# Front phase of a two-layer transformer kernel: gate products with fixed gate weights in four column groups, one transpose back per chunk, and half of the normalising on GpSimd

## The chip, the cores and the metric

The kernel runs on one core of one Trainium2 chip, as one launch. The metric is the device time of that launch in microseconds (us). Three runs of the kernel before gave 3704.92, 3708.88 and 3708.99 us; the median, 3708.88 us, is the time before.

## The reference

The whole program is two residual layers over 4096 tokens of 256 features. Only the first steps matter here; the layer norm, its transpose, the gate scores and the head weights are what the first phase of the kernel (the "front") makes.

```python
x = L0_attn_x                                   # (1, 4096, 256)
xn = _layernorm(x, axis=-1)                     # (x - mean) / sqrt(var + 1e-5)
x = x + attention(xn, W_down, tokeys, toqueries, tovalues, W_unify, b_unify) \
      + experts(xn, wg, bg, w1, b1, w2, b2, gamma, beta)
...
# in experts():  16 experts, top 2 of them per token
scores = jax.nn.softmax(x @ wg + bg, axis=-1)   # wg: (256, 16)
# in attention(): 16 heads of 16 features, one 16 x 16 matrix per head
xd = (x @ W_down).reshape(b, t, 16, 16)
keys = jnp.einsum('bthk,hik->bthi', xd, tokeys) * scale
```

All of it is float32. The second layer (a convolution, a scan, a gated MLP and eight experts) is untouched.

## The kernel before

The program is a row of phases (front, select, ffn0, attention, unify, router, mlp, experts). Each phase is a block with one instruction stream per engine, ordered by semaphores, and a barrier of all engines closes it (its instructions show as L90). So a phase ends when its last engine is done, and the next one starts about half a microsecond later.

The front (`front_phase`, lines 123 to 279) works through the tokens in `NCH` = 8 chunks of 512 tokens, that is `TC` = 4 tiles of 128 tokens by 256 features. For chunk n:

- SyncE loads it (`load`, L152) into one of four buffers `XS`; from chunk 4 on a load waits until the chunk that had the buffer is normalised.
- VectorE takes mean and variance (`statistics`: four bn_stats L239, four bn_aggr L242, the variance plus epsilon L245), ScalarE the square root (`root`, L213), VectorE the reciprocal (L250) and then four tensor_scalar of 128 x 256, (x - mean) * rstd, into `XN` (`normalise`, L252; the profile calls this tile "residual").
- TensorE turns the eight 128 x 128 blocks (`turn`, L179: the data is the loaded operand, the identity streams), ScalarE copies the two 128 x 512 results into `XNT` (`copy`, L218; "xn_t").
- TensorE multiplies with the gate weights (`gate`, L190). Here the token block of 128 columns is the loaded operand and the 16 gate columns stream: 4 tiles x 2 halves of the features = 8 matmuls, each of which the profile shows as two weight loads and two matmul records.
- VectorE adds the gate bias and writes the scores (`scores`, L257).

The order is written out by hand for each engine. TensorE does `turn(n)` and then `gate(n - 1)`. VectorE does `statistics(n + 1)`, `normalise(n)`, `scores(n - 2)`. Between chunk 0 and chunk 1 there is a one-time piece: VectorE spreads the head weights into six block-diagonal 128 x 128 tiles `BLK` (L268), TensorE transposes them (L200) into the two PSUM tiles `GP` that the gates use later, and ScalarE copies them to `BD` (L225). GpSimd has nothing to do in this phase. SyncE's queue also carries the weights: the three head weights ahead of chunk 1, and gate weights, gate bias, 512 KB of constants and `W_down` ahead of chunks 2 and 3.

The next phase (select) starts with VectorE work on the scores (L562) and TensorE products of `XNT` with `W_down` (L439).

Of the kernel before, what the change touches and what calls it, by code (L numbers as in the profile page):

```python
# [122 lines left out]
def front_phase(nc, x, w_down, head_weights, wg, bg, consts, CST, WD, BD, XN, XNT, SC, links):  # L123

    NB = 4
    with Phase(nc, "front") as ph:
# [9 lines left out]
        GP = [ph.ps(f"gate{k}") for k in range(2)]  # L136

# [4 lines left out]
        g_ready, g_copied = ph.sem("gate_ready"), ph.sem("gate_copied")  # L142
        blk_ready, bd_ready, bd_copied = (ph.sem("blocks_ready"), ph.sem("block_transposes_ready"),
# [4 lines left out]
        def _(sp):  # L148
# [7 lines left out]
            for n, w in enumerate(head_weights):  # L156
                sp.dma_start(HW[:, n, :, :], w.rearrange("(m h) i k -> (h i) m k", m=KC)).then_inc(w_in, 16)
# [3 lines left out]
            sp.dma_start(CST[:, RESET:EXPAND], consts[:, RESET:EXPAND]).then_inc(late_in, 16)  # L161
            sp.dma_start(WD[:, :, :], w_down.rearrange("(k p) n -> p k n", p=P)).then_inc(late_in, 16)
            load(2)
            load(3)
            for n in range(NB, NCH):
                sp.wait_ge(xg_ready, (n - NB + 1) * TC)
                load(n)

        @block.tensor
        def _(pe):  # L170
            ident = CST[:, IDENT:IDENT + P]

            def turn(n):
                pe.wait_ge(xg_ready, (n + 1) * TC)
# [19 lines left out]
            pe.wait_ge(w_in, 64)  # L194
            turn(0)
            for n in range(3 * KC):
                pe.wait_ge(blk_ready, n + 1)
                if n >= 2:
                    pe.wait_ge(bd_copied, n - 1)
                nc.tensor.transpose(GP[n % 2][:, 0:P], BLK[:, n, :], ident).then_inc(bd_ready, 1)  # L200
            pe.wait_ge(late_in, 64)
            for n in range(1, NCH):
                turn(n)
                if n == 1:
                    pe.wait_ge(bd_copied, 3 * KC)
                gate(n - 1)
            gate(NCH - 1)

        @block.scalar
        def _(act):  # L210
# [8 lines left out]

            root(0)  # L220
            root(1)
            copy(0)
            for n in range(3 * KC):
                act.wait_ge(bd_ready, n + 1)
# [2279 lines left out]
```

## Time and profile before

| What | Value |
|---|---|
| median of three runs | 3708.88 us (3704.92 to 3708.99) |
| span of the profiled execution | 3708.1 us, 0.8 us under the median; its own time outside the profiler is not given apart from the three runs |
| front phase in that span | 0.7 to 56.7 us (1.5% of the span) |
| TensorE busy in 12.8 to 56.7 us | 42.35 of 43.90 us |
| VectorE, ScalarE, GpSimd busy there | 24.40, 11.30, 0.00 us |
| one chunk of the front in its steady part | 5.01 us |

A profile is one execution. The timeline gives each instruction or merged group with its start and length; the windows give the busy time of each engine in a stretch; the waits say who waited for whom; the lines view groups instructions by source line and shape. A busy TensorE is one with a matmul between its recorded start and its modelled end, so the steps from one start to the next are the safer measure of its pace.

### The profile page before, as it was taken

Reading aid. Unit: us, or ns where it says so; the run is one execution under the profiler, and the core shown is the slowest. Engines: PE = TensorE matmul, PEld = TensorE weight load, DVE = VectorE, ACT = ScalarE, POOL = GpSimd, SP = SyncE. Lnnn points to the kernel's source line nnn. Section 1 sums busy time; section 2 is a strip of 40 time slices with the busy share of each in tenths; the row PEclk is TensorE's granted clock in tenths of the full one; section 3 lists DMA queues with packets and bytes.
Section 4 is the critical chain, followed back from the end, with each engine's and each line's share of the span. In section 5 each row is a group of like instructions: output and inputs, shape, how many; then the busy total and the mean of one; then the engine's idle time right before and its main releaser. Section 6 shows DMA issues by size and latency. Waiting matters only on the chain. (4 is left out here: it accounts for less than half of the span.)

```text
span 3708.1 us, 77955 instructions
## 1 busy us (share of the span) xinstructions
PE 3608.8 (97%) x31342; PEld 2065.1 (56%) x31342; DVE 3199.3 (86%) x4508; ACT 2643.1 (71%) x4950; POOL 367.6 (10%) x329
## 2 busy tenths in 40 slices
PE   7899999999999999999999999999998989999998
PEld 6587544444444444444444444444445668888887
DVE  6656899999999999999999999999975757766664
ACT  2455699888888898888989888989896442223332
POOL 0133100000000000000000000000002203403323
PEclk9899999999999999999999999999999999999999
DMA  4920322022022022112112202211012000122332
GB/s 133 256 41 18 113 21 29 4 30 26 7 23 33 6 21 24 19 9 30 24 7 26 27 6 24 33 7 7 4 31 84 34 2 27 56 97 63 82 85 39
DMA packets 297388, 149.13 MB, mean 40 GB/s; under 512 B 216097, under 2 KB 275559, under 8 KB 294480
## 3 DMA queue, kind: packets, MB, share of 16 engines
q1 hardware_dynamic: 284752, 133.61, 19.5%
q0 software_dynamic: 12288, 10.70, 1.7%
q8 instruction: 240, 3.93, 0.4%
q14 instruction: 108, 0.88, 0.1%
HBM read 86.44 MB, written 63.83 MB: 41 GB/s over the span
## 5 line engine op out<-in xcount | busy, mean ns | idle before, releaser
L1236 ACT ACTIVATE probs<-attention_scores_t_sums 128x512 f32<-128x512 f32 x4096 | 2142.4, 597 | 244.5 <-PE attention_scores_t_sums L1161 241.4
L1161 PE MATMUL attention_scores_t_sums<-q_operand,k_operand 50*128 50x512 f32 x2048 | 703.1, 443 | 7.9 <-ACTq L1251 6.1
L1155 PE MATMUL attention_scores_q_sums<-attention_k_operand,attention_q_operand 48*128 48x512 f32 x2048 | 701.2, 439 | 0.3
L1161 PE MATMUL attention_scores_t_sums<-attention_q_operand,attention_k_operand 50*128 50x512 f32 x2048 | 700.2, 443 | 0.0
L1155 PE MATMUL attention_scores_q_sums<-k_operand,q_operand 48*128 48x512 f32 x1952 | 669.9, 440 | 0.2
L1273 DVE TENSOR_REDUCE max_parts<-attention_scores_q_sums 128x1 f32<-128x512 f32 x1008 | 640.0, 672 | 1.1 <-PE attention_scores_q_sums L1155 1.1
L1273 DVE TENSOR_REDUCE attention_max_parts<-attention_scores_q_sums 128x1 f32<-128x512 f32 x992 | 630.0, 672 | 0.0
L1266 DVE TENSOR_REDUCE max_parts<-attention_scores_q_sums 128x2 f32<-128x1024 f32 x504 | 606.8, 1204 | 5.1 <-PE attention_scores_q_sums L1155 5.0
L1171 PE MATMUL attention_o_psum_sums<-probs,v_heads 128*32 128x256 f32 x8192 | 602.1, 388 | 0.0
L1171 PE MATMUL attention_o_psum_sums<-probs,attention_v_heads 128*32 128x256 f32 x8192 | 600.6, 388 | 0.0
L1266 DVE TENSOR_REDUCE attention_max_parts<-attention_scores_q_sums 128x2 f32<-128x1024 f32 x496 | 598.1, 1206 | 0.9 <-PE attention_scores_q_sums L1155 0.6
L1155 PEld LDWEIGHTS attention_scores_q_sums<-attention_k_operand,attention_q_operand 48*128 48x128 f32 x2048 | 320.0, 184 | 390.7 <-issue 119.3
L1155 PEld LDWEIGHTS attention_scores_q_sums<-k_operand,q_operand 48*128 48x128 f32 x1952 | 306.6, 185 | 370.4 <-issue 114.4
L1161 PEld LDWEIGHTS attention_scores_t_sums<-attention_q_operand,attention_k_operand 50*128 50x128 f32 x2048 | 335.1, 184 | 19.6 <-ACT probs L1236 17.5
L1161 PEld LDWEIGHTS attention_scores_t_sums<-q_operand,k_operand 50*128 50x128 f32 x2048 | 337.3, 184 | 10.9 <-ACTq L1251 6.3
L1171 PEld LDWEIGHTS attention_o_psum_sums<-probs,v_heads 128*32 128x32 f32 x8192 | 187.5, 108 | 276.4 <-issue 148.5
L1171 PEld LDWEIGHTS attention_o_psum_sums<-probs,attention_v_heads 128*32 128x32 f32 x8192 | 187.7, 108 | 274.3 <-issue 142.5
L1130 POOL TENSOR_TENSOR attention_neg_max_split<-attention_neg_max,attention_zero 128x8 fp32r<-128x8 f32 x63 | 12.7, 201 | 2310.3 <-DVE attention_neg_max L1280 2310.3
L2007 ACT ACTIVATE mlp_silu<-mlp_gate_sums,mlp_b_gate 128x512 f32<-128x512 f32 x64 | 44.2, 690 | 197.0 <-PE mlp_gate_sums L119 192.8
L119 PE MATMUL experts_out_sums<-experts_w_low,experts_hidden_high 128*128 128x256 f32 x512 | 144.9, 283 | 0.0
L119 PE MATMUL experts_out_sums<-experts_w_high,experts_hidden_high 128*128 128x256 f32 x512 | 143.7, 281 | 0.0
L119 PE MATMUL experts_out_sums<-experts_w_high,experts_hidden_low 128*128 128x256 f32 x512 | 143.7, 281 | 0.0
(331 smaller groups left out, 4674.8 us busy)
## 6 DMA issues: line engine op xcount, KB each, us to landing
expert_rows<-attention_empty_rows SPq DMA_DIRECT2D x16, 516.0 KB, 6.1
v_scratch<-value_chunk SPq DMA_DIRECT2D x16, 512.0 KB, 5.4
w_whole<-in_L_ffn_ew SPq DMA_DIRECT2D x8, 1024.0 KB, 6.7
experts_w_whole<-in_L_ffn_ew SPq DMA_DIRECT2D x8, 1024.0 KB, 5.5
q_operand<-q_scratch SPq DMA_DIRECT2D x24, 256.0 KB, 4.8
k_operand<-k_scratch SPq DMA_DIRECT2D x24, 256.0 KB, 6.4
attention_q_operand<-q_scratch SPq DMA_DIRECT2D x24, 256.0 KB, 4.8
attention_k_operand<-k_scratch SPq DMA_DIRECT2D x24, 256.0 KB, 6.6
```

Of the source, the lines that this page charges most:

```text
L119: mm = nc.tensor.matmul(out, lhs[l], rhs[r], start=first and n == 0, stop=last and n == 2)
L1130: nc.gpsimd.tensor_tensor(MS[par][:, :, 0, :], NEG[:, :, :], ZERO[:, :, :], ALU.add).then_inc(msplit, 1)
L1155: nc.tensor.matmul(SA[:, (2 * h + j) * CH:(2 * h + j + 1) * CH], QOP[b][64 * h:64 * h + ROWS, qt * P:(qt + 1) * P], KOP[b][64 * h:64 * h + ...
L1161: nc.tensor.matmul(ST[bank_n][:, :], KOP[b][64 * h:64 * h + ROWS + 2, kt * P:(kt + 1) * P], QOP[b][64 * h:64 * h + ROWS + 2, c * CH:(c + 1 ...
L1171: mm = nc.tensor.matmul(OP[64 * h + 32 * side:64 * h + 32 * side + 32, :], VH[b][:, 2 * u + j, h, :], PR[:, u % 4 * 4 + 2 * (1 - h) + j, s ...
L1236: nc.scalar.activation(PR[:, tile, :], ST[bank_n][:, :], ACT.Exp).then_inc(st_free, 1)
L1266: nc.vector.tensor_reduce(MPART[par][:, 0, u // 4, first:first + 2], SA[:, 0:2 * CH].rearrange("p (j k) -> p j k", j=2), AX.X, ALU.max).th ...
L1273: nc.vector.tensor_reduce(MPART[par][:, 1, u // 4, first + j:first + j + 1], SA[:, (2 + j) * CH:(3 + j) * CH], AX.X, ALU.max).then_inc(sa_ ...
L2007: nc.scalar.activation(G[m % 2], GP[m % 2][:, :], ACT.Silu, bias=BG[:, m:m + 1])\
```

## The change

Four things are changed, all in `front_phase`; the rest of the program is the same, with line numbers 56 higher.

1. `gate` swaps its operands: the 128 x 16 gate weights are loaded and 128 token columns stream. Each of the four token tiles j goes to its own group of 32 array columns, and so to PSUM partitions 32j to 32j + 15. ScalarE copies the result, experts by tokens, to `GS` (`by_expert`), TensorE transposes it back with one 128 x 128 transpose per chunk (`flip`) into `FP`, and `scores` reads `FP`, one chunk later than before.
2. `normalise` keeps two of the four tensor_scalar on VectorE; GpSimd does the other two. `turn(n)`, the reuse of the `XS` buffers and VectorE's `statistics(n + 1)` wait for GpSimd too (`xp_ready`).
3. The block-diagonal tiles are made on GpSimd, one per chunk ahead of chunks 2 to 7, transposed one per chunk (`block_diagonal`) into a PSUM tile of their own and copied one per chunk.
4. SyncE loads chunk 1 ahead of the head weights, and `W_down` and the 512 KB of constants last. VectorE normalises chunk 0 ahead of the statistics of chunk 1, and clears the two `GP` tiles once.

```diff
+        FP, BP = ph.ps("gate_by_token"), ph.ps("block_diagonal")
+        GS = [ph.sb(f"gate_by_expert{k}", [P, P]) for k in range(2)]
+        SHARED = TC // 2
...
             load(0)
             sp.dma_start(CST[:, 0:RESET], consts[:, 0:RESET]).then_inc(w_in, 16)
-            for n, w in enumerate(head_weights):
-                sp.dma_start(HW[:, n, :, :], w.rearrange("(m h) i k -> (h i) m k", m=KC)).then_inc(w_in, 16)
             load(1)
             sp.dma_start(WG[:, :, :], wg.rearrange("(k p) n -> p k n", p=P)).then_inc(late_in, 16)
             sp.dma_start(BG[:, :], bg.rearrange("(a n) -> a n", a=1).to_broadcast([P, E0])).then_inc(late_in, 16)
-            sp.dma_start(CST[:, RESET:EXPAND], consts[:, RESET:EXPAND]).then_inc(late_in, 16)
-            sp.dma_start(WD[:, :, :], w_down.rearrange("(k p) n -> p k n", p=P)).then_inc(late_in, 16)
+            for n, w in enumerate(head_weights):
+                sp.dma_start(HW[:, n, :, :], w.rearrange("(m h) i k -> (h i) m k", m=KC)).then_inc(late_in, 16)
             load(2)
             load(3)
             for n in range(NB, NCH):
-                sp.wait_ge(xg_ready, (n - NB + 1) * TC)
+                sp.wait_ge(xg_ready, (n - NB + 1) * (TC - SHARED))
+                sp.wait_ge(xp_ready, (n - NB + 1) * SHARED)
                 load(n)
+            sp.dma_start(WD[:, :, :], w_down.rearrange("(k p) n -> p k n", p=P)).then_inc(links.inputs, 16)
+            sp.dma_start(CST[:, RESET:EXPAND], consts[:, RESET:EXPAND]).then_inc(links.inputs, 16)
+            sp.wait_ge(links.inputs, REST)
+
+        @block.gpsimd
+        def _(pool):
+            def normalise(n):
+                k = n % 2
+                pool.wait_ge(xg_ready, n * (TC - SHARED) + 1)
+                for j in range(TC - SHARED, TC):
+                    nc.gpsimd.tensor_scalar(XN[:, n * TC + j, :], XS[n % NB][:, j, :], MV[k][:, j, 0:1],
+                                            RSTD[k][:, j:j + 1], ALU.subtract, ALU.mult).then_inc(xp_ready, 1)
+
+            for n in range(2):
+                normalise(n)
+            pool.wait_ge(w_in, 16)
+            pool.wait_ge(late_in, 80)
...
+            for n in range(2, NCH):
+                m = n - 2
+                dense = HW[:, m // KC, m % KC, :].unsqueeze(1).to_broadcast([P, 8, D])
+                nc.gpsimd.tensor_tensor(BLK[:, m, :].rearrange("p (h k) -> p h k", k=D), dense, diag, ALU.mult)\
+                    .then_inc(blk_ready, 1)
+                normalise(n)
...
             def gate(n):
                 pe.wait_ge(xt_ready, (n + 1) * KC)
                 if n >= 2:
-                    pe.wait_ge(g_copied, n - 1)
-                for j in range(TC):
-                    for q in range(KC):
+                    pe.wait_ge(gs_ready, n - 1)
+                for q in range(KC):
+                    for j in range(TC):
                         t = n * CH + j * P
-                        mm = nc.tensor.matmul(GP[n % 2][:, j * E0:(j + 1) * E0], XNT[:, q, t:t + P], WG[:, q, :],
+                        mm = nc.tensor.matmul(GP[n % 2][32 * j:32 * j + E0, 0:P], WG[:, q, :], XNT[:, q, t:t + P],
                                               start=(q == 0), stop=(q == KC - 1))
-                mm.then_inc(g_ready, 1)
+                mm.then_inc(bd_ready, 1)
+
+            def flip(n):
+                pe.wait_ge(gs_ready, n + 1)
+                if n:
+                    pe.wait_ge(f_used, n)
+                nc.tensor.transpose(FP[:, 0:P], GS[n % 2][:, :], ident).then_inc(bd_ready, 1)
...
             for n in range(1, NCH):
                 turn(n)
-                if n == 1:
-                    pe.wait_ge(bd_copied, 3 * KC)
+                if n >= 2:
+                    flip(n - 2)
+                    block_diagonal(n - 2)
                 gate(n - 1)
+            flip(NCH - 2)
             gate(NCH - 1)
+            flip(NCH - 1)
...
+            def by_expert(n):
+                act.wait_ge(bd_ready, gated(n))
+                if n >= 2:
+                    act.wait_ge(bd_ready, flipped(n - 2))
+                nc.scalar.copy(GS[n % 2][:, :], GP[n % 2][:, 0:P]).then_inc(gs_ready, 1)
...
             for n in range(1, NCH):
                 if n + 1 < NCH:
                     root(n + 1)
                 copy(n)
+                if n >= 2:
+                    block_diagonal(n - 2)
+                by_expert(n - 1)
+            by_expert(NCH - 1)
...
             statistics(0)
+            normalise(0)
             statistics(1)
-            normalise(0)
...
             for n in range(1, NCH):
                 if n + 1 < NCH:
+                    dve.wait_ge(xp_ready, n * SHARED)
                     statistics(n + 1)
                 normalise(n)
-                if n >= 2:
-                    scores(n - 2)
-            scores(NCH - 2)
-            scores(NCH - 1)
+                if n >= 3:
+                    scores(n - 3)
+            for n in range(NCH - 3, NCH):
+                scores(n)
```

How the instructions stand on TensorE, from the steady part of the front; the names are those of the profile (transposed_0 and _1 are the two halves of the features), and in brackets the semaphores that a row waits for. Before:

```order
L179 MATMUL front_transposed_0_sums<-constants,residual 128x128 [waits front_xn_t_ready,front_xn_ready]
L179 MATMUL front_transposed_0_sums<-constants,residual 128x128 x3
L179 MATMUL front_transposed_1_sums<-constants,residual 128x128 x4
L190 MATMUL front_gate_sums<-front_w_gate,xn_t 128x16 [waits front_xn_t_ready]
L190 MATMUL front_gate_sums<-front_w_gate,xn_t 128x16 x7
```

and now, from the turn of a later chunk to the gates of the one before it:

```order
L217 MATMUL front_transposed_0_sums<-constants,residual 128x128 [waits front_xn_t_ready,front_xn_ready_by_pool,front_xn_ready]
L217 MATMUL front_transposed_0_sums<-constants,residual 128x128 x3
L217 MATMUL front_transposed_1_sums<-constants,residual 128x128 x4
L236 MATMUL front_gate_by_token_sums<-constants,front_gate_by_expert 128x128 [waits front_gate_by_token_used,front_gate_by_expert_ready]
L242 MATMUL front_block_diagonal_sums<-constants,front_block_diagonal 128x128 [waits front_block_transposes_copied,front_blocks_ready]
L228 MATMUL front_gate_sums<-xn_t,front_w_gate 16x128 [waits front_gate_by_expert_ready,front_xn_t_ready]
L228 MATMUL front_gate_sums<-xn_t,front_w_gate 16x128 x7
```

The eight gate matmuls have their operands exchanged; two transposes per chunk, each with waits of its own, have come in ahead of them, and the turn waits for GpSimd as well.

How they stand on VectorE for one chunk of the steady part. Before:

```order
L239 BN_STATS front_stats<-front_x_chunk 128x6 [waits front_x_in3]
L239 BN_STATS front_stats<-front_x_chunk 128x6 x3
L242 BN_AGGR front_mean_var<-front_stats 128x2 [waits vector_chain]
L242 BN_AGGR front_mean_var<-front_stats 128x2 x3
L245 TENSOR_SCALAR front_variance<-front_mean_var 128x4 [waits vector_chain]
L250 RECIPROCAL front_rstd<-front_deviation 128x4 [waits front_deviation_ready]
L252 TENSOR_SCALAR residual<-front_x_chunk,front_mean_var,front_rstd 128x256 [waits vector_chain]
L252 TENSOR_SCALAR residual<-front_x_chunk,front_mean_var,front_rstd 128x256 x3
L257 TENSOR_TENSOR gate_scores<-front_gate_sums,front_b_gate 128x4x16 [waits front_gate_ready]
```

and now:

```order
L298 BN_STATS front_stats<-front_x_chunk 128x6 [waits front_x_in0,front_xn_ready_by_pool]
L298 BN_STATS front_stats<-front_x_chunk 128x6 x3
L301 BN_AGGR front_mean_var<-front_stats 128x2 [waits vector_chain]
L301 BN_AGGR front_mean_var<-front_stats 128x2 x3
L304 TENSOR_SCALAR front_variance<-front_mean_var 128x4 [waits vector_chain]
L309 RECIPROCAL front_rstd<-front_deviation 128x4 [waits front_deviation_ready]
L311 TENSOR_SCALAR residual<-front_x_chunk,front_mean_var,front_rstd 128x256 [waits vector_chain]
L311 TENSOR_SCALAR residual<-front_x_chunk,front_mean_var,front_rstd 128x256
L316 TENSOR_TENSOR gate_scores<-front_gate_by_token_sums,front_b_gate 128x4x16 [waits front_gates_and_transposes_ready]
```

Two tensor_scalar have left the chunk, and the statistics carry a wait for GpSimd that was not there.

On GpSimd, whose stream in this phase was empty, there now stands (the first rows; the last two repeat for chunks 3 to 7):

```order
L185 UNCONDITIONAL_BRANCH [waits barrier_Pool_Activation_PE_DVE_SP_gather]
L191 ISA
L191 TENSOR_SCALAR residual<-front_x_chunk,front_mean_var,front_rstd 128x256 [waits front_xn_ready]
L191 TENSOR_SCALAR residual<-front_x_chunk,front_mean_var,front_rstd 128x256
L202 TENSOR_TENSOR front_block_diagonal<-front_head_weights,constants 128x128 [waits front_late_weights_in,front_weights_in]
```

Its work for a chunk begins when VectorE's first tensor_scalar of that chunk is done. The row "ISA" is what the profile calls MODIFY_POOL_CONFIG; in the kernel before it stood in the select phase, ahead of the first tensor_tensor (L432).

## Rows read from the trace of the kernel before

**Rows 1.** The page: span of the execution.

```profile
span 3708.1 us, 77955 instructions
```

**Rows 2.** Windows: busy us of each engine, clock, DMA share, GB/s; front, then one chunk.

```profile
12.80:56.70 43.90, 42.35 (x198) 41.29 (x198) 24.40 (x103) 11.30 (x28) 0.00 (x0) 1.00 0.19 56
...
27.27:32.29 5.02, 5.02 (x26) 5.02 (x27) 3.54 (x15) 1.28 (x3) 0.00 (x0) 1.00 0.34 104
```

**Rows 3.** Timeline of TensorE's weight loads over one chunk: start, length, engine, line, tiles.

```profile
22.26 1.76 PEld L179 LDWEIGHTS front_transposed_sums<-constants,residual 128*128 128x128 f32 x8
24.00 3.54 PEld L190 LDWEIGHTS front_gate_sums<-front_w_gate,xn_t 128*128 128x128 f32 x16
27.27 0.90 PEld L179 LDWEIGHTS front_transposed_sums<-constants,residual 128*128 128x128 f32 x4
```

**Rows 4.** Waits, 0 to 57 us: who waited for whom, total, times, longest.

```profile
DVE gate_scores L257 <- PE front_gate_sums L190: 18.6, 8, 4.7
```

**Rows 5.** Timeline: the front's last scores and the next phase's first loads.

```profile
56.16 0.27 DVE L257 TENSOR_TENSOR gate_scores<-front_gate_sums,front_b_gate 128x64 f32<-128x64 f32 x1 [3.15 <-PE front_gate_sums L190]
...
56.72 0.50 PEld L439 LDWEIGHTS select_x_down_sums<-xn_t,w_down 128*128 128x128 f32 x2 [0.71 <-issue]
...
61.15 0.34 PEld L439 LDWEIGHTS select_x_down_sums<-xn_t,w_down 128*128 128x128 f32 x1 [0.52 <-issue]
61.93 0.19 PEld L439 LDWEIGHTS select_x_down_sums<-xn_t,w_down 128*128 128x128 f32 x1 [0.44 <-issue]
```

**Rows 6.** Lines by form, the front: busy, mean ns | idle before (loads, then copies).

```profile
L190 PEld LDWEIGHTS front_gate_sums<-front_w_gate,xn_t 128*128 128x128 f32 x128 | 28.2, 333 | 0.0
...
L225 ACT COPY block_diagonal_t<-front_gate_sums 128x128 f32<-128x128 f32 x6 | 1.4, 270 | 0.9 <-PE front_gate_sums L200 0.9
```

**Rows 7.** Windows: the start of the attention phase (columns as in rows 2).

```profile
407.00:416.80 9.80, 8.80 (x38) 4.62 (x40) 6.21 (x10) 6.92 (x12) 8.17 (x5) 0.50 0.79 308
```

**Rows 8.** Timeline of that stretch: 128 x 32 loads, 256 columns streamed, four column groups.

```profile
414.20 1.93 PE L1171 MATMUL attention_o_psum_sums<-probs,v_heads 128*32 128x256 f32 x16
414.63 0.20 PEld L1171 LDWEIGHTS attention_o_psum_sums<-probs,v_heads 128*32 128x32 f32 x4 [0.23 <-issue]
415.05 0.20 PEld L1171 LDWEIGHTS attention_o_psum_sums<-probs,v_heads 128*32 128x32 f32 x4 [0.23 <-issue]
...
416.06 0.28 PEld L1155 LDWEIGHTS attention_scores_q_sums<-k_operand,q_operand 48*128 48x128 f32 x1 [0.81 <-DVE max_parts L1273]
...
416.66 0.70 PE L1155 MATMUL attention_scores_q_sums<-k_operand,q_operand 48*128 48x512 f32 x2
```

**Rows 9.** Timeline of VectorE: one chunk without a wait.

```profile
13.81 1.40 DVE L239 BATCH_NORM_STATS2 front_stats<-front_x_chunk 128x6 f32<-128x256 f32 x4
...
15.94 1.38 DVE L252 TENSOR_SCALAR residual<-front_x_chunk,front_mean_var,front_rstd 128x256 f32<-128x256 f32 x4
17.23 1.40 DVE L239 BATCH_NORM_STATS2 front_stats<-front_x_chunk 128x6 f32<-128x256 f32 x4
```

**Rows 10.** Lines by form of GpSimd: one-input and two-input operations, busy, mean ns.

```profile
L1543 POOL TENSOR_TENSOR router_xn_low<-xn_t,router_xn_high 128x1024 fp32r<-128x1024 f32 x8 | 28.2, 3530 | 76.5 <-ACT router_xn_high L1539 76.5
...
L432 POOL TENSOR_TENSOR ffn_w_low<-select_w_whole,ffn_w_high 128x1024 fp32r<-128x1024 f32 x4 | 9.3, 2351 | 87.0 <-ACT ffn_w_high L545 87.0
...
L1942 POOL CAST first_expert_w_high<-w_whole 128x2048 fp32r<-128x2048 f32 x1 | 2.1, 2134 | 6.5 <-DMA w_whole<-in_L_ffn_ew 6.5
...
L1932 POOL COPY values<-expert_weights 128x32 f32<-128x32 f32 x2 | 0.5, 245 | 59.5 <-DVEq L1855 58.2 <-DMA expert_rows<-values,slots 1.3
```

**Rows 11.** Timeline of the front's first 13 us: VectorE and ScalarE.

```profile
4.79 1.41 DVE L239 BATCH_NORM_STATS2 front_stats<-front_x_chunk 128x6 f32<-128x256 f32 x4 [4.79 <-DMA front_x_chunk<-in_L_attn_x]
6.65 0.17 DVE L245 TENSOR_SCALAR front_variance<-front_mean_var 128x4 f32<-128x4 f32 x1
9.16 1.40 DVE L239 BATCH_NORM_STATS2 front_stats<-front_x_chunk 128x6 f32<-128x256 f32 x4 [2.34 <-DMA front_x_chunk<-in_L_attn_x]
```

**Rows 12.** DMA issues of the front: count, KB each, median us from issue to landing.

```profile
front_x_chunk<-in_L_attn_x SPq DMA_DIRECT2D x8, 512.0 KB, 4.0
```

More of the change, by code:

```diff
@@ L136, in front_phase, with gated, flipped, turned @@
         GP = [ph.ps(f"gate{k}") for k in range(2)]
+        FP, BP = ph.ps("gate_by_token"), ph.ps("block_diagonal")
+        GS = [ph.sb(f"gate_by_expert{k}", [P, P]) for k in range(2)]
+        SHARED = TC // 2
+        def gated(n):
+            return 3 * n + 1 - (n == NCH - 1)
+        def flipped(n):
+            return gated(n) + 1
+        def turned(m):
+            return 3 * m + 3
         x_in = [ph.sem(f"x_in{k}") for k in range(NB)]
@@ L185, in gate, with block_diagonal @@
                 if n >= 2:
-                    pe.wait_ge(g_copied, n - 1)
-                for j in range(TC):
-                    for q in range(KC):
+                    pe.wait_ge(gs_ready, n - 1)
+                for q in range(KC):
+                    for j in range(TC):
                         t = n * CH + j * P
-                        mm = nc.tensor.matmul(GP[n % 2][:, j * E0:(j + 1) * E0], XNT[:, q, t:t + P], WG[:, q, :],
+                        mm = nc.tensor.matmul(GP[n % 2][32 * j:32 * j + E0, 0:P], WG[:, q, :], XNT[:, q, t:t + P],
                                               start=(q == 0), stop=(q == KC - 1))
-                mm.then_inc(g_ready, 1)
-            pe.wait_ge(w_in, 64)
-            turn(0)
-            for n in range(3 * KC):
-                pe.wait_ge(blk_ready, n + 1)
-                if n >= 2:
-                    pe.wait_ge(bd_copied, n - 1)
-                nc.tensor.transpose(GP[n % 2][:, 0:P], BLK[:, n, :], ident).then_inc(bd_ready, 1)
-            pe.wait_ge(late_in, 64)
+                mm.then_inc(bd_ready, 1)
[4 more added lines that the diff above has]
+                nc.tensor.transpose(FP[:, 0:P], GS[n % 2][:, :], ident).then_inc(bd_ready, 1)
+            def block_diagonal(m):
+                pe.wait_ge(blk_ready, m + 1)
+                if m:
+                    pe.wait_ge(bd_copied, m)
+                nc.tensor.transpose(BP[:, 0:P], BLK[:, m, :], ident).then_inc(bd_ready, 1)
+            pe.wait_ge(w_in, 16)
+            turn(0)
+            pe.wait_ge(late_in, 80)
             for n in range(1, NCH):
                 turn(n)
-                if n == 1:
-                    pe.wait_ge(bd_copied, 3 * KC)
+                if n >= 2:
+                    flip(n - 2)
+                    block_diagonal(n - 2)
                 gate(n - 1)
+            flip(NCH - 2)
             gate(NCH - 1)
+            flip(NCH - 1)
         @block.scalar
@@ L218, in copy, with block_diagonal @@
                     nc.scalar.copy(XNT[:, m, n * CH:(n + 1) * CH], TP[n % 2][m][:, :]).then_inc(xt_ready, 1)
+            def by_expert(n):
[3 more added lines that the diff above has]
+                nc.scalar.copy(GS[n % 2][:, :], GP[n % 2][:, 0:P]).then_inc(gs_ready, 1)
+            def block_diagonal(m):
+                act.wait_ge(bd_ready, turned(m))
+                nc.scalar.copy(BD[:, m, :], BP[:, 0:P]).then_inc(bd_copied, 1)
             root(0)
@@ L222, in _ @@
             copy(0)
-            for n in range(3 * KC):
-                act.wait_ge(bd_ready, n + 1)
-                nc.scalar.copy(BD[:, n, :], GP[n % 2][:, 0:P]).then_inc(bd_copied, 1)
             for n in range(1, NCH):
@@ L250, in normalise @@
                 link(nc.vector.reciprocal(RSTD[k][:, :], STD[k][:, :]))
-                for j in range(TC):
+                for j in range(TC - SHARED):
                     nc.vector.tensor_scalar(XN[:, n * TC + j, :], XS[n % NB][:, j, :], MV[k][:, j, 0:1],
```

27 lines of the change are left out of this document (13 added, 14 removed).

## The prediction

> **What bounds the kernel now.** I read the windows first, by phase. The change touches only the front, the first 56.7 of 3708.1 us [rows 1, 5], so the question is how long the front is and who sets its pace. In its 43.9 us of steady work TensorE is busy 42.35 us, VectorE 24.40, ScalarE 11.30 and GpSimd 0.00, and one chunk takes 5.02 us in which TensorE never rests [rows 2]. The waits say the same from the other side: VectorE waits 18.6 us for gate results [rows 4]. TensorE is the bound.
>
> The timeline of TensorE's weight loads splits the chunk: the eight transposes take 24.00 - 22.26 = 1.74 us, the sixteen gate records 27.27 - 24.00 = 3.27 us, 0.20 us each [rows 3]. A gate record streams only 16 columns, so the time is that of loading 128 columns of tokens. The window prints a clock of 1.00, but those loads take 333 ns each [rows 6]; a 128 x 128 load of the next phase takes 0.34 us at 61.15 us and 0.19 us at 61.93 us [rows 5]. So the front runs at the lower clock level, 1.2 GHz, whatever the printed figure. I price TensorE at that level.
>
> That the front's end passes on is seen at its close: the last scores start at 56.16 us, wait 3.15 us for TensorE ahead of that, and the next phase begins at 56.72, behind a barrier [rows 5]. All engines wait there, so a shorter front moves everything behind it forward.
>
> **The change on TensorE.** Removed: 3.27 us of gate records per chunk. Added: eight products with 128 streamed columns, in four column groups. The nearest row is the attention phase at a granted clock of 0.50 [rows 7]: loads of four groups follow each other by 415.05 - 414.63 = 0.42 us with 256 columns streamed [rows 8], so four groups run side by side and 128 columns take 0.21. Two records per matmul make 16 records, four sets of four: 0.85 us. Around a column-grouped stretch there is a price: the last set starts 0.42 after its loads at 415.05 and streams 0.42, to 415.90; the next full-width load starts at 416.06, 0.16 later, and the second such matmul follows 416.66 - 416.06 = 0.60 later where a set of this length takes 0.42, so 0.17 more [rows 8]. Going in costs one pause, going out a pause and the exposed load: 0.16 + 0.16 + 0.17 = 0.5. The two added transposes (scores back, one head-weight tile) cost 1.74 / 8 = 0.22 each. A chunk on TensorE: 1.74 + 0.44 + 0.85 + 0.5 = 3.5 us. The one-time head-weight stretch between chunks 0 and 1 goes away; its six transposes are in this sum, one per chunk.
>
> **The change on VectorE and GpSimd.** This pair becomes the bound. VectorE's unhindered chunk is 13.81 to 17.23, 2.13 us from the first statistic to the first tensor_scalar and 1.29 for four tensor_scalar, 0.32 each [rows 9]. Now it does two (0.65) and the scores (about 0.2), so alone it needs 3.0 us. But `statistics(n + 1)` waits until GpSimd has done its half of chunk n - 1, and GpSimd starts when VectorE's first tensor_scalar of that chunk has ended. So the loop is 2.13 + 0.45 (that first tensor_scalar, 0.41, and a semaphore) + 2t + 0.08 (a semaphore) = 2.66 + 2t, with t the time of one 128 x 256 tensor_scalar on GpSimd.
>
> No row shows t. Below: one-input operations take 245 ns for 32 columns and 2134 for 2048 [rows 10], 0.94 ns a column on some 0.21 us; 256 columns then take 0.45, and back to back the second hides its start, 2t = 0.7. Above: a two-input operation of 1024 columns takes 3530 ns where it was slowest [rows 10], 3.2 ns a column on 0.2 us; 256 columns take 1.03, 2t = 2.06. Undisturbed two-input ones take 2351, t = 0.73. A tensor_scalar has one tensor input and two small ones, so I take a value between, nearer to one input: 2t = 1.1. The loop is then 3.76 us per chunk, just above TensorE's 3.5.
>
> GpSimd's six head-weight tiles (128 x 128, two inputs, about 0.5 us each by the same slope) stand between two chunks' halves, where it waits 2.1 us for VectorE's statistics; they cost nothing unless t eats that gap. ScalarE gets two copies of 128 x 128 at 270 ns [rows 6] on 1.28 us per chunk [rows 2]: about 1.9 of 3.76, covered. But its copy of a chunk's gates stands ahead of the next square root: counted from VectorE's first tensor_scalar of a chunk, TensorE begins the turn at 1.65 and ends the gates at 4.9, ScalarE's copy ends at 5.3 and the root at 5.6; it is wanted two loops after, at 7.5, so it holds nothing up. SyncE: a chunk lands 4.0 us after its issue [rows 12]; it is issued when the chunk four earlier is normalised and wanted three loops later, some 10 us. `W_down` and the constants go last and must land before the barrier: issued about 22 us, long before the end.
>
> For the GpSimd term the Trainium skill, GPSIMD Engine Reference, § 3.1 gives 1.03 cycles of 1.2 GHz per element for a light one-input loop and about 2.6 for two inputs; by it 256 columns are an estimated 0.22 to 0.55 us without the dispatch. No row here shows a tensor_scalar there; by those figures 2t would be 0.45 to 1.1, the loop TensorE's 3.5, and the kernel some 2 us faster than my sum.
>
> **The sum.** Start: chunk 0 is in at 4.79 and its variance ends at 6.82 [rows 11]; with the square root VectorE normalises it from 7.35 to 8.0, ahead of chunk 1's statistics (8.0 to 10.0) since they no longer wait until 9.16 [rows 11] behind the head weights. Statistics of chunk 2 follow, and tensor_scalar of chunk 1 starts at 10.0 + 2.15 = 12.15, where before chunk 1 began at 15.94 [rows 9]. Five loops: chunk 6 starts at 12.15 + 5 x 3.76 = 30.95, GpSimd ends its half at 32.5, TensorE turns chunk 6 from 32.6 and, 3.5 later, chunk 7 from 36.1. Tail: the turn 1.74, two transposes 0.44, gates of chunk 6 1.0, a copy with two semaphores 0.55, its transpose 0.25, gates of chunk 7 1.0, a copy 0.55, the transpose 0.45, scores and barrier 56.72 - 56.16 = 0.56 [rows 5]: 6.5, so the next phase starts at 42.6 where it started at 56.7. That is 14 us less. The runs' median is 3708.9, 0.8 above the span, and I take the 14 from it: 3694.9 us. With t at its ends the saving is 16 (TensorE's 3.5 binds) or 8.5.
>
> **Rivals.**
> - GpSimd is dear, as in the slowest two-input row: loop 4.7, 3700.4 us. For: VectorE works beside it all the time. Against: the undisturbed row of the same shape takes 2.35, not 3.53 us [rows 10], and a second tensor is not read.
> - TensorE's clock goes up, since it now streams 128 columns where it streamed 16. Then its chunk halves, GpSimd alone sets the end and the tail shrinks: 18 us, with a next phase that starts at the full clock 20: 3689 us. Against: in 44 us at 96% busy [rows 2] with the same transposes it never rose.
> - The first GpSimd instruction waits for its code. It could start at 7.8 and its half be done at 8.9; VectorE's statistics of chunk 2 want it at 10.0, so 1.1 us are covered. If the code comes like a chunk of x, 4.0 us from issue to landing [rows 12], and only from the first use, the start moves by 3: 3698 us. The four of L432, the first of them behind such a setup, average 2351 ns, but 87.0 us of idle time stand before them [rows 10], so they exclude nothing. The Trainium skill, GPSIMD Engine Reference, § 2.1 states such a load, 5.95 us after the library is changed; by it the move would be an estimated 5 us and the time 3700, or nothing if it starts with the setup row at 0.8 us.
> - Slower: a tensor_scalar with per-partition operands costs as much as 1024 columns of a two-input operation, 2.35 us [rows 10]. The loop becomes 7.4, chunk 7 ends on GpSimd at about 62, and the front ends at 68: 3720 us. Its point of decision is t = 1.6 us. Against: it would be over twice the price of the slowest row per column.
> - The gain does not arrive: the front is shorter and the select phase longer by as much, because its loads or its clock hold it. Against: that phase's first inputs are all in SBUF at the barrier. 3707 us.
>
> **How the numbers follow.** A change of 0.2%, 7.4 us, is about what a measurement of this kernel can tell from none. Forecast (saving 11 to 16.5) 0.58; dear GpSimd 0.13; full clock 0.10; late code 0.08; slower 0.05; no arrival 0.06. The first four are faster by over 0.2%, 0.89 in all, but the dear GpSimd by little more than that, so of its 0.13 I count 0.06 as no change: faster 0.83, same 0.12, slower 0.05. The forecast's own range is 3692 to 3698; taking in the clock case below it and the two dearer GpSimd cases above gives 3688 to 3702, which leaves out the last two and the edges.
>
> **What will show it.** In the profile after: loads of the gates in sets of four about 0.21 us apart; a chunk of 3.5 to 3.9 us; GpSimd's tensor_scalar at 0.4 to 0.75 us; VectorE's statistics waiting for GpSimd by some 0.9 us per chunk; the next phase at about 42.6 us and as long as before. I am wrong if TensorE's gate records follow each other singly, if GpSimd's instruction is over 1 us, or if the stretch from the barrier to the end is longer by more than 2 us.

## The result and the profile after

The changed kernel takes 3702.22 us (median of 11 runs, 3697.78 to 3705.44), the kernel before 3709.89 us in the same sitting (11 runs, 3704.92 to 3713.82). The ratio is 0.9978, 95% interval 0.9971 to 0.9986: faster by 0.22%, 7.7 us. The forecast was 14 us less, 3694.9; the measured time lies 0.2 us above the upper end of its range. So the direction was right and nearly half of the gain is missing.

The front did become shorter. In the profile after, the timeline of TensorE's weight loads over its last two chunks and of VectorE's first step behind the barrier reads (start, length, engine, line, operation, tiles):

```profile
41.78 1.57 PEld L217 LDWEIGHTS front_transposed_sums<-constants,residual 128*128 128x128 f32 x8 [2.35 <-DVE residual L311]
...
43.54 0.23 PEld L242 LDWEIGHTS ront_block_diagonal_sums<-constants,front_block_diagonal 128*128 128x128 f32 x1
44.10 0.58 PEld L228 LDWEIGHTS front_gate_sums<-xn_t,front_w_gate 128*16 128x16 f32 x16 [0.33 <-issue]
45.09 1.20 PEld L217 LDWEIGHTS front_transposed_sums<-constants,residual 128*128 128x128 f32 x8 [0.41 <-issue]
...
49.90 0.30 PEld L495 LDWEIGHTS select_x_down_sums<-xn_t,w_down 128*128 128x128 f32 x2 [0.79 <-issue]
...
49.92 1.05 DVE L618 TENSOR_REDUCE select_token<-gate_scores 128x32 f32<-128x512 f32 x1 [0.32 <-PEq L90]
```

The next phase starts at 49.90 us, where it started at 56.72 [rows 5]: 6.8 us earlier. A whole chunk on TensorE, turn to turn without a wait in its middle, is 45.09 - 41.78 = 3.31 us, where it was 5.02 [rows 2, 3]. The sixteen gate loads take 0.58 us instead of 3.54, and from the first of them to the next turn it is 45.09 - 44.10 = 0.99 us where it was 3.27.

But TensorE now waits 2.3 us or more ahead of each turn of the steady part (2.35 at 41.78), and 0.41 ahead of the last. The windows (columns as in rows 2) say so in sums, from 12.80 us to the front's end and for one chunk, and the waits name who waits for whom (8 to 46 us: total, times, longest):

```profile
12.80:49.90 37.10, 23.06 (x198) 16.89 (x199) 17.24 (x73) 12.18 (x35) 19.77 (x21) 1.00 0.23 74
26.09:31.29 5.20, 3.35 (x26) 2.49 (x26) 2.94 (x13) 1.71 (x5) 2.88 (x4) 1.00 0.69 248
```

```profile
POOL residual L191 <- DVE residual L311: 21.8, 7, 7.4
...
DVE front_stats L298 <- POOL residual L191: 11.6, 6, 2.3
```

No engine is full. A chunk takes 5.20 us, and in it TensorE is busy 3.35, VectorE 2.94, GpSimd 2.88. VectorE waits for GpSimd and GpSimd waits for VectorE: a serial loop. It is even longer than the 5.02 us of before. The first normalising on the two engines, then one turn of the loop, then VectorE's share of chunk 6, in the timeline:

```profile
7.87 2.53 POOL L191 TENSOR_SCALAR residual<-front_x_chunk,front_mean_var,front_rstd 128x256 f32<-128x256 f32 x2 [7.43 <-DVE residual L311]
...
10.49 1.41 DVE L298 BATCH_NORM_STATS2 front_stats<-front_x_chunk 128x6 f32<-128x256 f32 x4 [0.48 <-POOL residual L191]
...
12.63 0.73 DVE L311 TENSOR_SCALAR residual<-front_x_chunk,front_mean_var,front_rstd 128x256 f32<-128x256 f32 x2
...
26.09 1.40 DVE L298 BATCH_NORM_STATS2 front_stats<-front_x_chunk 128x6 f32<-128x256 f32 x4 [2.15 <-POOL residual L191]
...
28.23 0.74 DVE L311 TENSOR_SCALAR residual<-front_x_chunk,front_mean_var,front_rstd 128x256 f32<-128x256 f32 x2
...
28.75 2.51 POOL L191 TENSOR_SCALAR residual<-front_x_chunk,front_mean_var,front_rstd 128x256 f32<-128x256 f32 x2 [2.32 <-DVE residual L311]
...
31.29 0.43 DVE L298 BATCH_NORM_STATS2 front_stats<-front_x_chunk 128x6 f32<-128x256 f32 x1 [2.15 <-POOL residual L191]
...
38.63 0.74 DVE L311 TENSOR_SCALAR residual<-front_x_chunk,front_mean_var,front_rstd 128x256 f32<-128x256 f32 x2
```

Read it from one statistics step to the next: 26.09, tensor_scalar at 28.23 (2.14 later), GpSimd at 28.75 (0.52), 2.51 us of GpSimd, and VectorE's next statistics at 31.29. The form 2.66 + 2t of the prediction holds: with 2t = 2.51 it gives 5.17 for 5.20. What fails is t, 1.26 us where 0.55 was put in.

With a loop that is longer, the front still ends earlier because of its end. In the kernel before, the turns of the last two chunks are:

```profile
42.31 1.76 PEld L179 LDWEIGHTS front_transposed_sums<-constants,residual 128*128 128x128 f32 x8
...
47.33 1.76 PEld L179 LDWEIGHTS front_transposed_sums<-constants,residual 128*128 128x128 f32 x8
```

Up to the turn of chunk 6 the earlier start of the front is all but spent: 41.78 where it was 42.31. Then the last turn begins at 45.09 instead of 47.33, and from it to the next phase it takes 4.81 us instead of 56.72 - 47.33 = 9.39.

### The profile page after: what moved, and what is told of

It reads as the page before. It is cut to its first block and busy times, and to the rows that moved or that the text cites. A ratio compares the mean times of both kernels' runs of the same rounds, so it can differ in the third digit from the quotient of the medians.

```text
span 3703.4 us, 78005 instructions
## 1 busy us (share of the span) xinstructions
PE 3590.2 (97%) x31350; PEld 2044.3 (55%) x31350; DVE 3198.8 (86%) x4488; ACT 2644.4 (71%) x4958; POOL 384.9 (10%) x351
```

## The experiments

Every experiment but the last two edits the changed kernel. The first question was whether GpSimd's share holds the loop, and by what: its price, or the wait in VectorE's queue.

**All four tensor_scalar on VectorE.**

```diff
-        SHARED = TC // 2
+        SHARED = 0
...
-                    dve.wait_ge(xp_ready, n * SHARED)
```

with GpSimd's `normalise` and the other waits on `xp_ready` taken out.

> The changed kernel with all four tensor_scalar of a chunk back on VectorE; GpSimd keeps the head-weight tiles, the gates stay in column groups. Theory (GpSimd's half sets the pace, loop = 2.66 + 2t with t = 1.26 us): without it the loop is VectorE's own, 2.13 + 1.29 + 0.2 = 3.6 us, just above TensorE's 3.4, against 5.20. The last turn moves from 45.1 us to about 36, the front ends near 41 us, and the kernel takes about 9 us less than the change: 3693 us. Rival (the loop is bound by something else that GpSimd's half only hides, such as TensorE at the half clock or the loads of x): a loop above 4.5 us and less than 4 us gained, 3699 us or more.

Measured: 3693.11 us, ratio to before 0.9957 (0.9943 to 0.997). The windows of one chunk, the timeline of VectorE over it, and the next phase's first load:

```profile
24.91:28.47 3.56, 1.87 (x26) 1.42 (x26) 3.46 (x16) 1.61 (x5) 0.00 (x0) 1.00 0.44 170
```

```profile
24.91 1.40 DVE L286 BATCH_NORM_STATS2 front_stats<-front_x_chunk 128x6 f32<-128x256 f32 x4
...
27.04 1.38 DVE L299 TENSOR_SCALAR residual<-front_x_chunk,front_mean_var,front_rstd 128x256 f32<-128x256 f32 x4
...
28.47 0.74 DVE L286 BATCH_NORM_STATS2 front_stats<-front_x_chunk 128x6 f32<-128x256 f32 x2
...
38.29 0.30 PEld L482 LDWEIGHTS select_x_down_sums<-xn_t,w_down 128*128 128x128 f32 x2 [0.79 <-issue]
```

VectorE alone is faster than VectorE and GpSimd together: it is busy 3.46 of 3.56 us, the front ends 11.6 us earlier than with the change and the kernel takes 9.1 us less. The rival falls. Half of the normalising on GpSimd, as it is built here, is a loss. The median is the one expected, but the front ends 2.7 us before the 41 us expected, in part because TensorE's clock rose inside it (last section).

**One of four on GpSimd, and three of four.** `SHARED = 1` and `SHARED = 3`, nothing else.

> The changed kernel with one of the four tensor_scalar of a chunk on GpSimd instead of two. Theory (loop = 2.66 + t per instruction given to GpSimd): 2.66 + 1.26 = 3.92 us, the last turn at about 38 us, 7 us less than the change: 3695 us. Rival (a fixed price for handing a chunk to GpSimd and back, not a price per instruction): the loop falls by clearly less than 1.26 us, to 4.5 or more, and under 4 us are gained.

> The changed kernel with three of the four tensor_scalar of a chunk on GpSimd instead of two. Theory (loop = 2.66 + 1.25 for each instruction on GpSimd): 6.4 us a chunk, the last turn at about 54.4, the front's end at about 59 and 9 us more than with the change: 3711 us, as slow as before or slower. Rival (the price is mostly in handing over, not in the instructions): the loop stays below 5.8 us and the time below 3707 us.

Measured: 3696.71 us (0.9962, 0.9949 to 0.9976) with one, 3712.24 us (1.0004, 0.9995 to 1.0013) with three. VectorE and GpSimd with one:

```profile
25.06 1.06 DVE L311 TENSOR_SCALAR residual<-front_x_chunk,front_mean_var,front_rstd 128x256 f32<-128x256 f32 x3
...
25.57 1.47 POOL L191 TENSOR_SCALAR residual<-front_x_chunk,front_mean_var,front_rstd 128x256 f32<-128x256 f32 x1 [2.33 <-DVE residual L311]
...
29.73 1.47 POOL L191 TENSOR_SCALAR residual<-front_x_chunk,front_mean_var,front_rstd 128x256 f32<-128x256 f32 x1 [2.32 <-DVE residual L311]
```

and GpSimd with three (the last line is cut off by the window):

```profile
26.75 3.62 POOL L191 TENSOR_SCALAR residual<-front_x_chunk,front_mean_var,front_rstd 128x256 f32<-128x256 f32 x3 [2.32 <-DVE residual L311]
...
33.07 1.22 POOL L191 TENSOR_SCALAR residual<-front_x_chunk,front_mean_var,front_rstd 128x256 f32<-128x256 f32 x1 [2.32 <-DVE residual L311]
```

From start to start the loops are 4.16 and 6.32 us, for 2.66 + 1.47 = 4.13 and 2.66 + 3.62 = 6.28. So the price is by the instruction (1.47, 1.26 and 1.21 us each with one, two and three), and the form of the loop holds with all of them. With three, the whole gain of the change is gone: that is the "slower" rival's mechanism, reached by count instead of by price.

**Four buffers instead of two** for mean, variance, deviation and its reciprocal, so that VectorE may run ahead of GpSimd; the share stays at half.

```diff
-        MV = [ph.sb(f"mean_var{k}", [P, TC, 2]) for k in range(2)]
+        MV = [ph.sb(f"mean_var{k}", [P, TC, 2]) for k in range(NB)]
...
-                    dve.wait_ge(xp_ready, n * SHARED)
+                    if n >= 3:
+                        dve.wait_ge(xp_ready, (n - 2) * SHARED)
```

> The changed kernel with four buffers instead of two for mean, variance and reciprocal deviation, so that VectorE's statistics wait for GpSimd two chunks later; GpSimd still does half. Theory (the loop is a serial chain because VectorE waits for GpSimd, neither engine is full): the loop becomes the longest of VectorE 3.0, GpSimd 2 x 1.26 + 0.40 + 0.15 = 3.1 and TensorE 3.4 us; the last turn at about 36.5 us, some 8 to 9 us less than the change: 3693 to 3694 us. Rival (the two engines, now at work together, slow each other): GpSimd's tensor_scalar goes above 1.5 us or VectorE's operations lengthen beside it, the loop stays above 4 us, and under 6 us are gained.

Measured: 3692.85 us, 0.9956 (0.9943 to 0.997). GpSimd's timeline, and VectorE's waits from 8 to 34 us (total, times, longest):

```profile
19.50 2.52 POOL L190 TENSOR_SCALAR residual<-front_x_chunk,front_mean_var,front_rstd 128x256 f32<-128x256 f32 x2 [1.02 <-DVE residual L309]
...
22.64 2.52 POOL L190 TENSOR_SCALAR residual<-front_x_chunk,front_mean_var,front_rstd 128x256 f32<-128x256 f32 x2 [0.26 <-DVE residual L309]
...
26.19 2.52 POOL L190 TENSOR_SCALAR residual<-front_x_chunk,front_mean_var,front_rstd 128x256 f32<-128x256 f32 x2 [0.66 <-DVE residual L309]
...
29.34 2.52 POOL L190 TENSOR_SCALAR residual<-front_x_chunk,front_mean_var,front_rstd 128x256 f32<-128x256 f32 x2 [0.26 <-DVE residual L309]
```

```profile
DVE front_rstd L307 <- ACT front_deviation L260: 1.9, 2, 1.0
DVE gate_scores L314 <- PE front_gate_by_token_sums L235: 1.7, 3, 0.8
```

The same dear instruction, still 2.52 us for two, now costs nothing beyond its share: the three chunks shown take 3.14, 3.55 and 3.15 us, 3.28 in the mean, and VectorE's wait for GpSimd is gone from the list. So it was not the price alone that ate the gain but the price inside a wait that two buffers made. What is late next is ScalarE: its square root stands behind the copies of the chunk before in its queue, a copy by expert last, and holds VectorE up twice in the front, by up to 1.0 us.

**Old gate products, with GpSimd's half and without it.** These two take the column groups out: tokens as loaded operand again, 16 columns streamed, no copy by expert and no transpose back.

```diff
-                        mm = nc.tensor.matmul(GP[n % 2][32 * j:32 * j + E0, 0:P], WG[:, q, :], XNT[:, q, t:t + P],
+                        mm = nc.tensor.matmul(GP[n % 2][:, j * E0:(j + 1) * E0], XNT[:, q, t:t + P], WG[:, q, :],
```

> The changed kernel with the gate products of before (tokens as weights, 16 columns streamed, no copy and no transpose back); GpSimd still does half of the normalising. Theory (with t = 1.26 us the column groups are hidden in the loop): TensorE's chunk is 1.74 + 0.22 + 3.27 = 5.2 us, the same as the loop's 5.20, so the loop stays at 5.2 to 5.3; only the tail, with two stretches of gates of 3.3 us after the last turn at 45.1, gets longer: the front ends at 53 to 54 us, some 4 us later than with the change, and 2 more if the select phase again starts at the half clock: 3706 to 3708 us. Rival (the column groups gave the loop's gain): the loop rises by 2 us a chunk and the front becomes longer than that of before, 3712 us or more.

> The changed kernel with the gate products of before and all four tensor_scalar on VectorE: of the change only the new order of loads and first chunk, and the head-weight tiles on GpSimd, are left. Theory (TensorE's chunk at the half clock, 1.74 + 0.22 + 3.27 = 5.2 us, binds again, and the head start is spent on six transposes that now stand in the chunks): the same as before and as the kernel with old gates and GpSimd's half, 3709 us; the front ends at 55 to 56 us. Rival (the head start of some 3 us is a gain by itself): the front ends below 54 us, 3706 us or less.

Measured: 3709.95 us (0.9998, 0.9989 to 1.0007) with the half on GpSimd, 3709.73 us (0.9996, 0.9987 to 1.0005) without it. TensorE's loads with the half, over one chunk:

```profile
26.11 1.60 PEld L213 LDWEIGHTS front_transposed_sums<-constants,residual 128*128 128x128 f32 x8
27.69 0.23 PEld L232 LDWEIGHTS ront_block_diagonal_sums<-constants,front_block_diagonal 128*128 128x128 f32 x1
27.91 3.54 PEld L224 LDWEIGHTS front_gate_sums<-front_w_gate,xn_t 128*128 128x128 f32 x16
31.31 0.77 PEld L213 LDWEIGHTS front_transposed_sums<-constants,residual 128*128 128x128 f32 x4
...
41.74 1.64 PEld L213 LDWEIGHTS front_transposed_sums<-constants,residual 128*128 128x128 f32 x8
...
56.47 0.50 PEld L472 LDWEIGHTS select_x_down_sums<-xn_t,w_down 128*128 128x128 f32 x2 [0.71 <-issue]
```

TensorE's chunk, 31.31 - 26.11 = 5.20 us, is as long as GpSimd's loop. So inside the loop the column groups of the change bring nothing; what they bring is the end. Chunk 6 is turned at 41.74 us here and at 41.78 with the change, but from there to the next phase it takes 14.73 us here and 8.12 with the change. The theory was right on the loop and put the end too early: it had the last turn at 45.1 us, but TensorE needs 5.1 us for chunk 6 and comes to it at 46.9. So 53 to 54 us became 56.5, and the time lies 2 us above the 3706 to 3708 expected. The four kernels side by side (median, and where the next phase's first weight load stands in the profile):

| gate products | all on VectorE | half on GpSimd |
|---|---|---|
| one after another | 3709.73 us, 54.8 | 3709.95 us, 56.5 |
| column groups | 3693.11 us, 38.3 | 3702.22 us, 49.9 |

Before: 3709.89 to 3710.31 us in the sittings, 56.7. The column groups are worth 16.6 us with all on VectorE, and GpSimd's half takes 9.1 of them back. No run separates the column groups from the higher clock that comes with them (last section). The new order of loads and of the first chunk, left alone in the kernel at the upper left, ends the front 1.9 us earlier, which its time (within 0.1% of before) doesn't show.

**One on GpSimd and four buffers together.**

> Both edits that helped: one tensor_scalar of a chunk on GpSimd, and four buffers for mean, variance and reciprocal deviation. Theory (with the wait gone, VectorE's own work sets the pace: 2.13 + 3 x 0.325 + 0.2 = 3.3 us against 3.5 with all four): the last turn at about 33 us, and a front some 1 us shorter than with all on VectorE: 3691.5 to 3692.5 us. Rival (GpSimd's share brings nothing that VectorE cannot do itself, since its end is awaited and the two slow each other): 3693 us or more, no better than all four on VectorE.

Measured: 3690.56 us, 0.9941 (0.9927 to 0.9954), the fastest version here, 20 us under before. Its front ends at 36.4 us; VectorE's chunk is 25.94 - 22.70 = 3.24 us without a wait in it:

```profile
22.70 1.40 DVE L297 BATCH_NORM_STATS2 front_stats<-front_x_chunk 128x6 f32<-128x256 f32 x4
...
24.84 1.06 DVE L309 TENSOR_SCALAR residual<-front_x_chunk,front_mean_var,front_rstd 128x256 f32<-128x256 f32 x3
...
25.94 0.42 DVE L297 BATCH_NORM_STATS2 front_stats<-front_x_chunk 128x6 f32<-128x256 f32 x1
```

Against all on VectorE (3693.11 us, in another sitting) the two intervals overlap, but each of its five runs is below each of those five, and its front ends 1.9 us earlier. So a share on GpSimd can pay, if little: one instruction, off VectorE's path.

**What a GpSimd instruction costs.** Two each of seven kinds behind GpSimd's last chunk, into a tile of their own (`room` hands out its next columns), for example:

```diff
+            for w in (C // 2, C, 2 * C):
+                for rep in range(2):
+                    nc.gpsimd.tensor_scalar(room(w), whole[:, 0:w], a, b, ALU.subtract, ALU.mult)
```

> The changed kernel with 14 more GpSimd instructions behind its last chunk, two of each kind, into a tile that nothing reads: tensor_scalar with two per-partition operands on 128, 256 and 512 columns, on 256 columns with two constants and with one per-partition operand, tensor_tensor and tensor_copy on 256 columns. The time itself means nothing. Theory (the price is by column, and the per-partition operands make it dear): 128 columns 0.65, 256 columns 1.25, 512 columns 2.4 us; with constants or one operand clearly less, 0.5 to 0.8; tensor_tensor 256 about 0.7 to 0.8 by the 128 columns' 0.40; a copy 0.45. Rival (a fixed price per instruction of nearly 1 us, columns cheap): 128 columns above 1.0 and 512 below 1.8 us.

VectorE does little beside them, three additions of scores. The lines view by form (busy, mean ns of one):

```profile
L217 POOL TENSOR_SCALAR front_rule<-front_x_chunk,front_mean_var,front_rstd 128x512 f32<-128x512 f32 x2 | 4.1, 2070 | 0.0
L217 POOL TENSOR_SCALAR front_rule<-front_x_chunk,front_mean_var,front_rstd 128x256 f32<-128x256 f32 x2 | 2.4, 1218 | 0.0
L219 POOL TENSOR_SCALAR front_rule<-front_x_chunk 128x256 f32<-128x256 f32 x2 | 2.1, 1066 | 0.0
L221 POOL TENSOR_SCALAR front_rule<-front_x_chunk,front_mean_var 128x256 f32<-128x256 f32 x2 | 1.8, 919 | 0.0
L217 POOL TENSOR_SCALAR front_rule<-front_x_chunk,front_mean_var,front_rstd 128x128 f32<-128x128 f32 x2 | 1.6, 789 | 0.0
L223 POOL TENSOR_TENSOR front_rule<-front_x_chunk 128x256 f32<-128x256 f32 x2 | 1.4, 720 | 0.0
...
L225 POOL COPY front_rule<-front_x_chunk 128x256 f32<-128x256 f32 x2 | 0.7, 392 | 0.0
```

From 256 to 512 columns the price rises by 852 ns, 3.3 ns a column, on a fixed part of 1218 - 852 = 366 ns. The price is by column, as the theory had it, but it missed where it comes from: constants in place of the per-partition operands save only 152 ns, dropping one of the two arithmetic steps together with its operand saves 299, and a product of two whole tensors (720 ns) is far cheaper than subtracting and multiplying with two small operands (1218 ns).

**Both kernels profiled once more.**

> The kernel before, unchanged, profiled once more, to see how far phases behind the front differ between two executions. Theory (the change acts in the front alone; the 2 us less in the select phase and the 5 us more in the mlp phase between the two profiles are scatter): front 56.7 us again to 0.3 us, but select, mlp or attention off the first profile by 2 us or more. Rival (select gained because of the change): select within 0.5 us of the first profile, 110 us from its first weight load.

> The changed kernel, unchanged, profiled once more, beside the second profile of before. Theory: the front ends at 49.9 us again to 0.3 us, the mlp phase is 3 us or more shorter than the 282.6 us of its first profile. Rival (the shorter front costs something in the mlp phase): the mlp phase takes 282 us again.

One run each: 3711.45 us before, 3701.46 after. The fronts repeat: the next phase starts at 56.83 us before and at 49.45 after, 0.45 below the first profile's 49.90, where 0.3 was allowed. Behind the front a phase is counted here from the first weight load on its own lines to the next phase's (loads on the lines of a helper that phases share are left out). The mlp phase takes 277.3 and 277.9 us before, 282.6 and 280.0 after, and 276.8 to 280.3 in the variants: both profiles after lie above both before, and the second is 2.6 us under the first, not the 3 asked for. Since variants with shorter fronts do not share it, scatter is likely but not shown. The select phase takes 110.3 and 111.3 us before, 108.4 and 108.8 after, and 107.3 to 108.9 in all variants. There both the theory (2 us or more between two profiles of before) and the rival's bound (0.5) missed, but some 2 us less come with every version of the change, with the old gates too, so not from the column groups.

Behind the front as a whole, from its end to the end of the span, the profiles take 3651.4 and 3652.8 us before, 3653.5 and 3650.2 after: gains and losses of up to 5 us a phase nearly cancel, and no loss repeats.

## Why the prediction was right in direction and wrong in size

- **TensorE's price: right.** Sets of gates were put at 0.21 us, sixteen records and both pauses at 0.85 + 0.5 = 1.35, a chunk at 3.5. Measured between 43.54 and 45.09, less 0.22 for the head-weight transpose: 1.33; a chunk 3.31.
- **The pair as the new bound, and its form: right.** 2.66 + 2t fits loops with one, two and three instructions on GpSimd.
- **The failing step: "I take a value between, nearer to one input: 2t = 1.1".** It measured 2.51, above even the upper bound of 2.06, and 1.26 us for one is past the 1 us that the prediction itself named as a sign of being wrong. A tensor_scalar was placed by its number of tensor inputs. The rows of one-input and two-input operations [rows 10] were real, but they did not enclose it: the two arithmetic steps with constants already take 1066 ns, with the per-partition operands 1218, and a product of two tensors 720. The light-loop figure of the Trainium skill (GPSIMD Engine Reference, § 3.1 Elementwise), weighed in the prediction, pointed further off: 1.03 cycles an element for one input. Its 2.6 for two inputs, 2.2 ns at the 1.2 GHz given there, is near what the products show ((720 - 402) / 128 = 2.5 ns a column), but tensor_scalar takes 3.3 ns, 4.0 cycles, and the measurement decides.
- **With that one term put right the sum comes out up to the last turn.** VectorE's tensor_scalar of chunk 1 start at 12.63 instead of 12.15, since the statistics ahead of them wait 0.48 for GpSimd's first half. Five loops of 5.17 end at 38.5 (measured 38.63), TensorE's last turn starts at 45.09, and the phase ends 4.8 us later: 49.9. The tail was put at 6.5, which would have given 51.6 and a saving of 5; it was shorter mostly because TensorE went to the higher clock at about 46 us, as the last turn's 1.20 beside 1.57 us shows. With three instructions on GpSimd, where the lower clock held almost to the end, it took 6.18. So the rise of the clock, a rival of its own in the prediction, gave back some 6.18 - 4.81 = 1.4 us of what GpSimd cost, and that part of the result is luck.
- **The price of the wait was seen, its size not.** "Some 0.9 us per chunk" of VectorE waiting became 2.15. With this t the choice between two buffers and four is worth 9 us; the prediction named the wait and did not ask what would remove it.
- **Rivals.** The dear GpSimd was the right rival, but at 2t = 2.06 it too was priced too low (3700.4 us for it, 3702.2 measured). The code load did not show: the first half on GpSimd starts 0.5 us after VectorE's first tensor_scalar, as the later ones do, and takes 2.53 us, a later one 2.52. The clock did rise inside the front, but a loop that GpSimd holds cannot use it before the tail. The decision point of the slower rival, t = 1.6, stood 0.34 above the measured t, closer than 0.05 of chance suggests; three instructions at 1.2 us passed it.
- **ScalarE's order** "holds nothing up" was right for the loop of 5.20 us (one wait of 0.8 us in the last chunk, while GpSimd was still busy); with four buffers, at 3.28 us a chunk, it holds VectorE up by up to 1.0 us.

Not settled: which part of the change shortens the select phase by some 2 us, and how much of the longer mlp phase is scatter.

## What to carry to other kernels

Before work is given to an idle engine, price that very operation there, in its form; rows of other operations with fewer or more inputs are no bounds for it. Then look at what the hand-over makes the giver wait for: a dear helper off the path costs nothing, and the same helper inside a two-buffer loop sets the pace. When a change has two parts, run each alone: here one part was worth 16.6 us and the other took 9.1 of it back.

## What was not expected of the hardware

**The clock rose early with the column groups.** The windows print 1.00 on both sides of this rise, as for the front before, so the loads have to be read. With all on VectorE and column groups:

```profile
14.55 1.57 PEld L205 LDWEIGHTS front_transposed_sums<-constants,residual 128*128 128x128 f32 x8 [3.79 <-issue]
...
17.92 1.04 PEld L205 LDWEIGHTS front_transposed_sums<-constants,residual 128*128 128x128 f32 x8 [0.89 <-DVE residual L299]
...
21.35 0.86 PEld L205 LDWEIGHTS front_transposed_sums<-constants,residual 128*128 128x128 f32 x8 [1.66 <-DVE residual L299]
```

Eight transposes go from 1.57 to 0.86 us at about 18.4 us: from 1.2 to 2.4 GHz. What TensorE did ahead of it: two turns, one stretch of column-grouped gates and half of a third turn, with waits of up to 3.8 us between. The kernel that differs from it in the gate products and what belongs to them alone, and in which TensorE never rests from its second turn on, stays at the lower level through the whole front and 3 us into the next phase:

```profile
54.82 0.50 PEld L459 LDWEIGHTS select_x_down_sums<-xn_t,w_down 128*128 128x128 f32 x2 [0.70 <-issue]
...
57.55 0.34 PEld L459 LDWEIGHTS select_x_down_sums<-xn_t,w_down 128*128 128x128 f32 x1 [0.52 <-issue]
58.26 0.19 PEld L459 LDWEIGHTS select_x_down_sums<-xn_t,w_down 128*128 128x128 f32 x1 [0.37 <-issue]
```

With the change as it is, the first profile shows the rise at 45.9 us, the second already short spells of it from 26 us on; the loop was 5.20 us in both.

**GpSimd's and VectorE's tensor_scalar lengthen each other.** On GpSimd it takes 1.22 us alone (three in a row, 3.62, while VectorE waits); where two of VectorE's tensor_scalar run on beside it, 1.47, and VectorE's own did not lengthen there (three in 1.06 us, 0.32 a step as in [rows 9]). Beside VectorE's statistics it did not change (2.52 for two, with four buffers). But where VectorE's begin while GpSimd is already at work, VectorE's lengthen: two take 0.86 instead of 0.73 us in the last chunk of the changed kernel, and four take 1.71 instead of 1.38 beside the head-weight tiles with all on VectorE:

```profile
40.60 0.86 DVE L311 TENSOR_SCALAR residual<-front_x_chunk,front_mean_var,front_rstd 128x256 f32<-128x256 f32 x2
```

```profile
7.37 1.71 DVE L299 TENSOR_SCALAR residual<-front_x_chunk,front_mean_var,front_rstd 128x256 f32<-128x256 f32 x4
```
